# A rewritten prelude for an eight-core, two-layer decoder: token rows in two halves, scaling moved from POOL to DVE, norm roots moved from DVE to POOL

**Trace summary.** How to read it: one execution, slowest core, us unless ns; L and a number is a source line. 1 busy time by engine, 2 the same in 40 slices (tenths; PEclk the granted TensorE clock), 3 DMA queues, 4 the chain that set the end, 5 groups by cost and what they waited for, 6 DMA issues and landing times.

```text
span 433.8 us, 6197 instructions; the slowest of 8 cores (421.8 to 433.8 us)
## 1 busy us (share of the span) xinstructions
PE 377.2 (87%) x2075; PEld 281.3 (65%) x2075; DVE 312.5 (72%) x644; ACT 263.1 (61%) x582; POOL 209.3 (48%) x149
## 2 busy tenths in 40 slices
PE   5999749999999999888887948996879988998997
PEld 2443428877777778676774433775659777895675
DVE  1878926888988897998899899899863224636322
ACT  2467834667777776776676799797446244751221
POOL 7261998799899988999884000277000000000000
PEclk9988865788888887999996969899899789899999
DMA  7901032111111111120013004000677240000000
GB/s 201 301 7 54 2 97 48 50 48 50 49 51 48 54 53 43 54 88 6 1 27 169 2 15 180 0 2 5 264 248 286 73 196 0 2 2 0 0 2 12
DMA packets 6513, 30.20 MB, mean 70 GB/s; under 512 B 953, under 2 KB 1986, under 8 KB 5202
## 3 DMA queue, kind: packets, MB, share of 16 engines
q1 hardware_dynamic: 6482, 29.80, 20.3%
HBM read 29.60 MB, written 0.20 MB: 69 GB/s over the span
## 4 chain that ended last, share of the span: by engine, by line
PE 50%; DVE 17%; ACT 16%; issue 10%; DMA 4%; POOL 2%; SPq 0%; ACTq 0%; DVEq 0%; POOLq 0%
PE bank L1193 42%; ACT PR L541 4%; ACT bank L558 4%; PE bank L1323 3%; ACT sqj L577 2%; DMA CTXP<-ctxT_dram 2%; DVE PROD L932 2%; DMA QK<-wkv_dram 2%; DVE scan_mem L924 1%; ACT UD L659 1%; DVE stats L800 1%; PE bank L1416 1%; POOL QK L399 1%; ACT PROD L628 1%; PE bank L1517 1%
## 5 line engine op out<-in xcount | busy, mean ns | idle before, releaser
L416 POOL TENSOR_TENSOR Y<-Y,PROD 128x1024 f32<-128x1024 f32 x32 | 75.2, 2351 | 5.7 <-DVE PROD L932 5.7
L550 ACT ACTIVATE PT<-bank 128x256 f32<-128x256 f32 x64 | 31.5, 492 | 48.7 <-PE bank L1323 48.7
L1193 PE MATMUL bank<-sqj,QK 128*128 128x256 f32 (+1 forms) x128 | 42.2, 417 | 19.5 <-ACT PR L541 17.5
L1193 PEld LDWEIGHTS bank<-ATTN,PT 128*128 128x128 f32 x384 | 55.8, 219 | 2.9 <-issue 2.9
L1193 PE MATMUL bank<-ATTN,PT 128*128 128x17 f32 x384 | 54.5, 269 | 2.0 <-DVE XN L942 2.0
L915 DVE TENSOR_REDUCE mx<-bank 128x2 f32<-128x256 f32 x64 | 35.5, 556 | 26.5 <-PE bank L1193 26.5
L541 ACT ACTIVATE PR<-bank,mx 128x256 f32<-128x256 f32 (+1 forms) x128 | 46.8, 423 | 0.0
L1193 PE MATMUL bank<-sqj,QTO 128*128 128x256 f32 (+1 forms) x128 | 41.6, 412 | 0.0
L1193 PEld LDWEIGHTS bank<-sqj,QK 128*128 128x128 f32 x128 | 22.9, 221 | 28.8 <-issue 26.0
L558 ACT ACTIVATE bank<-UD,A 128x510 f32<-128x510 f32 x64 | 41.3, 680 | 0.0
L932 DVE TENSOR_TENSOR PROD<-scan_mem,bank 128x1024 f32<-128x1024 f32 x32 | 38.7, 1211 | 0.1
(11 more groups left out here) (302 smaller groups left out, 834.3 us busy)
## 6 DMA issues: line engine op xcount, KB each, us to landing
da_mem<-b_scratch SPq DMA_DIRECT2D x10, 512.0 KB, 3.8
QTC<-b_scratch SPq DMA_DIRECT2D x6, 512.0 KB, 3.8
WEA<-we_dram SPq DMA_DIRECT2D x4, 768.0 KB, 9.7
QK<-wkv_dram SPq DMA_DIRECT2D x1, 2048.0 KB, 7.6
WQ<-wq_dram SPq DMA_DIRECT2D x1, 2048.0 KB, 8.2
UD<-wo_dram SPq DMA_DIRECT2D x1, 2048.0 KB, 8.9
X<-x_dram SPq DMA_DIRECT2D x1, 1024.0 KB, 7.4
QK<-w_dram SPq DMA_DIRECT2D x1, 1024.0 KB, 11.2
```

The source lines that it names most:

```text
L416: pool.tensor_tensor(ys, ys, PROD[:, m % 2].rearrange("p (k b) l -> p k (b l)", k=KD), ALU.add).then_inc(ev("y_acc"), 1)
L550: act.activation(PT[:, u % 2, :, 0:nk, :], bank[2][:].rearrange("p (j k q) -> p j k q", j=2, k=2)[:, :, 0:nk, :], ACT.Copy).then_inc(ev("p ...
L1193: return pe.matmul(o, l, r, start=start, stop=stop)
```

**Starting point.**

- time, median of 2 runs: 447.63 us (446.71 to 448.55)
- profiled execution, its own time: 435.52 us
- span of the profile, slowest core (core 1): 433.8 us
- spans of all cores: 421.8 to 433.8 us
- granted TensorE clock by core: 0.869 (core 1) to 0.947

**Task.**

```python
# layer norm of x, then BitLinear projections: rows of x quantised to 8 bits, weights to -1, 0, 1
sw = 1.0 / jnp.clip(jnp.mean(jnp.abs(w)), 1e-05, None)
wq = jnp.clip(jnp.round(w * sw), -1.0, 1.0) / sw
sx = 127.0 / jnp.clip(jnp.max(jnp.abs(x), axis=-1, keepdims=True), 1e-05, None)
xq = jnp.clip(jnp.round(x * sx), -128.0, 127.0) / sx
y = jnp.einsum('bse,oe->bso', xq, wq)          # q, k, v
...
# state-space block on the context (256 channels, 16 states)
u = silu(conv(in_proj(ctx)) + conv_b)          # 4 taps
dt, B, C = split(x_proj(u), [8, 16, 16])
dt = softplus(dt_proj(dt) + dt_proj_b)         # computed as relu(v) + log(1 + exp(-|v|))
h[l] = exp(dt * A) * h[l-1] + (dt * u) * B;  y = sum_n C * h + D * u
```

**Modification.** x arrives in two halves of four tiles, with the context between them and the attention weights last. Each half is normalised and scaled for itself, and ScalarE rounds the first. The rows projected from the convolution are laid out in groups so that the scan's C rows and the time-step rows are carried as two fp32r parts (a high part by ScalarE, a low part by DVE); the time-step projection and the C rows then run as fp32r matmuls. Softplus is computed for each half by itself. DVE scales and masks the queries and scales the keys straight from PSUM; POOL does neither any more, and makes the D*u start of Y ahead of the scan. ScalarE's magnitudes of the two FFN weights move from the start into four places of the loop. The inverse root of each layer norm becomes one addition on DVE and one power on POOL; the roots of the cross-attention norms stay on DVE.

```diff
-            get("x", X[:])
+            get("xa", X[:, 0:T // 2, :])
             get("ctxT", CTX[:, :, TAPS - 1:])
+            get("xb", X[:, T // 2:, :])
+            get("own", own_[:])
+            get("dtw", dtw[:])
...
+            own(pool.memset(mhalf[:], -0.5))
+            def root(n, y, v):
+                pool.wait_ge(ev("var"), n)
+                pool.tensor_tensor(y, v, mhalf[:, 0:v.shape[-1]], ALU.pow).then_inc(ev("root"), 1)
...
+            own(pool.tensor_copy(DTWS[:], dtw[:]))
+            for group in (1, 3):
+                part = slice(2 * NS * group, 2 * NS * (group + 1))
+                pool.tensor_tensor(DTWS[part, :], dtw[part, :], DTWS[part, :].bitcast(F32), ALU.subtract
+                                   ).then_inc(ev("sel"), 1)
+                pool.wait_ge(ev("sel"), 2 + group // 2)
+            root(2, ny[:, hi], nv[:, hi])
...
-            for c in range(2):
-                cs = slice(c * 512, c * 512 + 512)
-                for k in range(KD):
-                    pool.wait_ge(ev("q_raw"), 2 * c + k + 1)
-                    own(pool.tensor_scalar(QTO[:, k, cs], QT[:, k, cs], own_[:, 7:8], 1.0, ALU.mult, ALU.mult))
-                    pool.tensor_scalar(QT[:, k, cs], QT[:, k, cs], own_[:, 6:7], 1.0, ALU.mult, ALU.mult
-                                       ).then_inc(ev("q_out0"), 1)
-                pool.wait_ge(ev("sbc"), c + 1)
-                for k in range(KD):
-                    pool.wait_ge(ev("k_raw"), 2 * c + k + 1)
-                    pool.tensor_tensor(KT[:, k, cs], KT[:, k, cs], SBC[:, cs], ALU.mult).then_inc(ev("k_out"), 1)
+            pool.wait_ge(ev("scales"), 1)
+            scale_w0(0)
+            scale_w0(1)
+            pool.wait_ge(ev("si"), 2)
+            pool.tensor_tensor(DIAG, identf[:].unsqueeze(1).broadcast_to([P, T, P]),
+                               si[:].unsqueeze(2).broadcast_to([P, T, P]), ALU.mult).then_inc(ev("diag"), 1)
+            scale_w0(2)
+            scale_w0(3)
+            rest = slice(2 * KD * D, 4 * KD * D)
+            pool.wait_ge(ev("w0_scaled"), 4)
+            own(pool.tensor_scalar(T2f[:, rest], T2f[:, rest], MAGIC + 1, MAGIC - 1, ALU.min, ALU.max))
+            pool.tensor_scalar(W0T[:, 2:4].rearrange("p j k o -> p (j k o)"), T2f[:, rest], -MAGIC, 1.0, ALU.add, ALU.mult
+                               ).then_inc(ev("w0t"), 1)
+            pool.wait_ge(ev("sbc_mm"), 2)
+            pool.wait_ge(ev("u"), 4)
+            for k in range(KD):
+                own(pool.tensor_scalar(Y[:, k, :], U[:, k, :], pch[:, k, TAPS + 1:TAPS + 2], 1.0, ALU.mult, ALU.mult))
...
-            pool.wait_ge(ev("dt_sum"), KD)
-            half = slice(TOK // 2, TOK)
-            pool.tensor_tensor(DTU[:, 0, half], DT[:, 0, half], U[:, 0, half], ALU.mult).then_inc(ev("dt_ready"), 1)
+            pool.wait_ge(ev("dt_ready"), 1)
+            scan_inputs(0)
             pool.wait_ge(ev("dt_ready"), 2)
-            scan_inputs(0)
             scan_inputs(1)
-            for k in range(KD):
-                own(pool.tensor_scalar(Y[:, k, :], U[:, k, :], pch[:, k, TAPS + 1:TAPS + 2], 1.0, ALU.mult, ALU.mult))
...
-            act.wait_ge(load["cf"], whole["cf"])
-            act.activation(U.rearrange("p k n -> p (k n)"), CF[:].rearrange("p k n -> p (k n)"), ACT.Abs,
-                           accum_out=absW[:, 4:5]).then_inc(ev("abs_w"), 1)
-            act.wait_ge(ev("abs_w"), 5)
-            act.wait_ge(load["cp"], whole["cp"])
-            act.activation(U.rearrange("p k n -> p (k n)"), CP[:].rearrange("p k n -> p (k n)"), ACT.Abs,
-                           accum_out=absW[:, 5:6]).then_inc(ev("abs_w"), 1)
-            act.wait_ge(ev("abs_w"), 6)
...
+                act.activation(XRH[:, c * 512:c * 512 + 512], bank[4 + 2 * c][:], ACT.Copy).then_inc(ev("x_hi"), 1)
+                act.activation(XRB[2 * NS:4 * NS, c * 512:c * 512 + 512], bank[4 + 2 * c][2 * NS:4 * NS, :], ACT.Copy
+                               ).then_inc(ev("b_out"), 1)
+            def round_x(tiles):
+                for t in tiles:
+                    act.wait_ge(ev("x_scaled"), t + 1)
+                    act.activation(XQ[:, t, :], XN[:, t, :], ACT.Copy, bias=-MAGIC).then_inc(ev("xq_act"), 1)
             def magnitudes(c):
-                act.wait_ge(ev("u"), 4)
+                act.wait_ge(ev(("xq_act", "xq")[c]), T // 2)
                 for k in range(KD):
                     act.wait_ge(ev("dt_mm"), 2 * c + k + 1)
-                    act.activation(T1[:, k, c * 512:c * 512 + 512], bank[5 + 2 * c - k][:], ACT.Abs,
-                                   bias=pch[:, k, TAPS + 2:TAPS + 3]).then_inc(ev("dt_abs"), 1)
-            act.wait_ge(ev("xq"), T)
+                    act.activation(TM[c][:, k, :], bank[5 + 2 * c - k][:], ACT.Abs, bias=pch[:, k, TAPS + 2:TAPS + 3]
+                                   ).then_inc(ev("dt_abs"), 1)
+            def exponential(c):
+                act.wait_ge(ev("dt_abs"), KD * (c + 1))
+                act.activation(TE[c], TM[c], ACT.Exp, scale=-1.0).then_inc(ev("dt_exp"), 1)
+            def logarithm(c):
+                act.wait_ge(ev("dt_exp"), c + 1)
+                act.activation(TL[c], TE[c], ACT.Ln, bias=onesf[:, 0:1]).then_inc(ev("dt_ln"), 1)
+            def token_scales(c):
+                act.wait_ge(ev("sbc_mm"), c + 1)
+                act.activation(SBC[:, c * 512:c * 512 + 512], bank[2 + c][:], ACT.Copy).then_inc(ev("sbc"), 1)
+            conv_out(0, 0)
+            act.wait_ge(load["w0"], whole["w0"])
+            w0_magnitude(0)
+            w0_magnitude(1)
+            conv_out(0, 1)
+            w0_magnitude(2)
+            w0_magnitude(3)
             x_rows(0)
+            round_x(range(T // 2))
+            conv_out(1, 0)
+            magnitudes(0)
             act.wait_ge(ev("xq_t"), 1)
             act.activation(XQT[:, 0, :], bank[0][:].bitcast(BF16), ACT.Copy).then_inc(ev("xqt"), 1)
+            conv_out(1, 1)
+            token_scales(0)
+            token_scales(1)
+            exponential(0)
             x_rows(1)
-            magnitudes(0)
-            for c in range(2):
-                act.wait_ge(ev("sbc_mm"), c + 1)
-                act.activation(SBC[:, c * 512:c * 512 + 512], bank[2 + c][:], ACT.Copy).then_inc(ev("sbc"), 1)
             magnitudes(1)
-            act.wait_ge(ev("dt_abs"), 4)
-            act.wait_ge(ev("w0t"), 4)
-            act.activation(T2, T1, ACT.Exp, scale=-1.0).then_inc(ev("dt_exp"), 1)
+            exponential(1)
             act.activation(A2[:], pch[:, :, TAPS + 3:], ACT.Exp).then_inc(ev("a_exp"), 1)
-            for i in range(4):
-                act.wait_ge(ev("qk_mm0"), 4 + i + 1)
-                act.activation(KT[:, i % 2, i // 2 * 512:i // 2 * 512 + 512], bank[i][:], ACT.Copy, scale=swi[:, 1:2]
-                               ).then_inc(ev("k_raw"), 1)
-            act.wait_ge(ev("dt_exp"), 1)
-            for k in range(KD):
-                act.activation(T3[:, k, :], T2[:, k, :], ACT.Ln, bias=onesf[:, 0:1]).then_inc(ev("dt_ln"), 1)
+            logarithm(0)
+            logarithm(1)
...
+            def ffn_magnitude(i):
+                part = slice(i * KD * F // PIECES, (i + 1) * KD * F // PIECES)
+                act.wait_ge(load["cf"], whole["cf"])
+                for j, raw in enumerate((CF, CP)):
+                    act.wait_ge(ev("abs_w"), 4 + 2 * i + j)
+                    act.activation(absJ[1], raw[:].rearrange("p k n -> p (k n)")[:, part], ACT.Abs,
+                                   accum_out=absW[:, 4 + 2 * i + j:5 + 2 * i + j]).then_inc(ev("abs_w"), 1)
...
+                if g in (6, 10, 14, 18):
+                    ffn_magnitude(g // 4 - 1)
...
+            def variance(n, v, src):
+                dve.tensor_scalar(v, src, EPS, None, ALU.add).then_inc(ev("var"), 1)
+                dve.wait_ge(ev("root"), n)
+            def deviations(n, tiles):
                 ts = slice(tiles[0], tiles[-1] + 1)
-                own(inverse_root(mv[:, ts, 1], 1.0, EPS, 1.0, nv[:, ts], ny[:, ts], nt[:, ts], ni[:, ts]))
+                variance(n, nv[:, ts], mv[:, ts, 1])
...
-            sums(range(T))
-            deviations(range(T))
-            normalise("ln0", range(T))
+            first, second = halves
+            dve.wait_ge(load["xa"], whole["xa"])
+            sums(first)
+            deviations(1, first)
+            normalise("ln0", first)
+            dve.wait_ge(ev("ln0"), T // 2)
+            row_maxima(XN, first)
+            dve.wait_ge(load["xb"], whole["xb"])
+            sums(second)
+            dve.tensor_scalar(nv[:, T // 2:], mv[:, T // 2:, 1], EPS, None, ALU.add).then_inc(ev("var"), 1)
+            row_scales(first)
+            scale_rows(XN, first)
+            dve.wait_ge(ev("root"), 2)
+            normalise("ln0", second)
+            dve.wait_ge(ev("ln0"), T)
+            row_maxima(XN, second)
+            row_scales(second)
             dve.wait_ge(ev("mean_mm"), 1)
```

(186 more changed lines are left out.)

243 lines of the change are left out of this document (102 added, 141 removed).

**Outcome.** New time over old: 1.044, so slower.

The changed kernel takes 467.81 us (median of 11 runs, 463.54 to 474.76), against 447.88 us for the kernel before (10 runs, 444.23 to 449.28). The ratio is 1.044, with a 95% interval of 1.041 to 1.047: slower by 20 us.

The account below looks back on a forecast made before the run. The prediction took DVE and POOL to bound the scan's start, and seven roots to lie on the last-ending chain. Prelude -3, loop magnitudes +1.5 and roots -7.5 made -9 us of 447.63: 438.5 us, range 429 to 448.

Parts of the forecast that it names:

- The prelude's step: Before the loop: DVE's work about the same, ending near 56 us, first scan at 59 to 61, some 6 us earlier; 3 credited.
- strongest way to a slower end: DVE idles in the new prelude, last time steps pass 60 us, ACT insertions stall the loop; slow POOL powers: 453 us.
- this exponential would hardly move: Prelude: first attention exponential, at 63.98 us before, stays about there, as value rows wait for last keys, then twelve clock-keeping matmuls.
- The magnitudes: In the loop: ACT gains 3.8 us of FFN magnitudes plus eight accumulator reads, has some slack; charged 1 to 2 us.
- The roots: Behind the loop: each layer-norm root falls from 2.0 to about 0.8 us; seven on the last-ending chain save about 7.5.

**Why the prediction was wrong.**

The prediction said 438.5 us, faster by 9; measured were 467.8 against 447.9, slower by 20. All three terms of its sum missed, the first by its sign and the other two by size. It split the gain into 3 us from the prelude, less 1.5 for the magnitudes of the FFN weights in the loop, plus 7.5 from the roots of the layer norms.

**The main cause: two placements.** The change put the FFN magnitudes into four places of the loop on ScalarE, and it put one short DVE operation, the low part of the first projected rows, behind the whole quantisation of the second half of x. With both taken back the kernel takes 440.3 us beside 441.5 of the kernel before on the same chip (ratio of the medians 0.997, where the changed kernel has 1.044), and the loop ends at 223 us instead of 244 to 251. With only the magnitudes taken out of the loop the ratio was 1.019, with only the order of the prelude mended (the low part, and TensorE's last convolution ahead of its transposes) 1.027. Two medians of one and the same kernel differed by up to 1%.

**The prelude's step had the wrong sign: 3 us of gain forecast, a loss measured.** The prediction took DVE's work up to the last time steps as about the same and as done in a row, ending near 56 us, and let the first scan come at 59 to 61 us. It ended at 65.4, and the scan came at 77.05. The waits were left out: the low part, whose input was ready at 19.8 us, was made at 30.4, TensorE stood idle for 8.7 us before the time-step projection, and DVE then for 9.05 us before the first exponential. Moving the low part and one convolution ahead brought the first scan from 77.56 to 66.45 on core 0; with the magnitudes out of the loop the same moves brought the loop's end from 236.4 to 223.0 us, 13 us. The work was short too: DVE was busy for 46.7 us up to the last time steps, against 41.4 before. Two groups that ran while POOL was busy make 5.1 us of the difference: four normalisations took 3.99 us where four later ones took 1.38, and four scalings 3.62 us where the first four took 1.14. The prediction did name an idle DVE in the new prelude, with stalls in the loop, as its strongest way to a slower end, and priced it too low, at 453 us.

**Even the repaired order would not have given the forecast.** With both placements mended the time steps are complete at 54.3 us on core 0, 1.6 us earlier than on that core before, and the first scan runs at 64.62, 1.4 us earlier and not 6. DVE has the maxima of the third attention unit ahead of that scan in its program, and those wait behind value rows, 24 clock-keeping matmuls (4.15 and 2.75 us) and scores. The kernel before shows the same order, which the prediction and the description ahead of it left out of what holds the first scan up; there the third unit's scores waited for the first attention exponential at 63.98 us (core 1):

```profile
64.73 0.77 PE L1193 MATMUL bank<-sqj,QK 128*128 128x128 f32 x2 [5.50 <-ACT PR L541]
...
66.28 0.42 DVE L915 TENSOR_REDUCE mx<-bank 128x2 f32<-128x256 f32 x1 [8.89 <-PE bank L1193]
```

The prediction held both that this exponential would hardly move and that the scan would come at 59 to 61 us; with the third unit's maxima ahead of the scan and its scores behind that exponential, the second could not come without the first. A sum over DVE ended where another engine's chain set the start.

**The magnitudes were mis-sized: 1.5 us forecast, 13 us measured.** With the prelude mended, taking them out of the loop moved the loop's end from 235.8 to 223.0 us on one chip; with the prelude as it was, the end came 8 and 15 us earlier than in two profiles of the changed kernel on other chips. ScalarE was only about 70% busy in the loop, and that was taken for slack. But a head unit passes from TensorE to DVE to ScalarE and back, and each of the four places holds ScalarE for 1.6 us (1.2 of magnitudes, 0.4 of accumulator reads), 6.5 us in all. Around the first place on core 4, TensorE is busy for 1.92 of 4 us, and its granted clock falls with it: from 1.00 to 0.57 in the next 4 us, 0.62 to 0.68 from 100 to 130 us with stretches at 0.50 (the lower of its two levels, 1.2 GHz), and back to 1.00 after the last place. With both placements taken back the same core, on another chip, stayed at 0.90 to 1.00 there. Two steps of the loop took 13.1 to 14.8 us on core 0 instead of 10.3. How much of the extra time is the delay and how much the clock was not measured apart.

**The roots were mis-sized: 7.5 us forecast, about 2 measured.** Each was to save 1.2 us. The prediction put a root with its hand-overs at 0.8 us by a guess ("a small POOL operation"), and no run shows that. A power of 128x4 takes 1.01 us on POOL; one root of the changed kernel, on POOL and on DVE:

```profile
331.49 1.01 POOL L373 TENSOR_TENSOR ny<-nv,mhalf 128x4 f32<-128x4 f32 x1 [5.54 <-DVE nv L844]
```

```profile
331.25 0.16 DVE L844 TENSOR_SCALAR nv<-mv 128x4 f32<-128x4 f32 x1
332.54 1.38 DVE L854 TENSOR_SCALAR XN<-X,mv,ny 128x256 f32<-128x256 f32 x4 [1.13 <-POOL ny L373]
```

That is 1.29 us from start to start where the ten DVE steps took 1.99, so 0.7 us for a root, and by that estimate 5.6 us for the eight behind the loop. The cores showed 197 us turned to 194.5 at the high clock and 214 to 212 at the low; where the other 3 us went was not followed. In the kernel before with this part alone the time did not move (ratio of the medians 1.002).

**What is not a cause.** In the first profiles the part behind the loop took 10 to 16 us longer on six of eight cores, at a mean granted clock of 0.81 to 0.82 where the kernel before had 0.91 to 0.95. It looks like an effect of the change. But on another chip the kernel before spent 212 to 215 us there on every core, at 0.80 to 0.82, and the changed kernel with its roots on DVE 211 to 216 us on six. Both kernels show both levels. The Trainium skill, "TensorE: Matmul & The Clock Gate", section "Seeing it yourself", says that a peak-current limiter holds a whole die at 13/16 of the clock when three of its cores run dense matmuls. The steady 0.81 agrees with that share; the extent does not, since in several profiles two neighbouring cores of a die sat low and the other two high (with only the order mended, cores 0 and 1 took 212 us behind the loop, and cores 2 and 3 about 195). What puts a pair of cores on one level or the other stays open.

**What to carry to other kernels.**

An engine that is 70% busy in a chain of hand-overs has no slack for 1.6 us in one piece: put such work where the timeline shows the engine waiting for something else, here the prelude. When operations are put in order by hand, look for the short one that another engine waits for and set it right behind its input; a sum of one engine's work is only a lower bound until each wait in it has been followed to its releaser, and until the operations ahead of the one that is to come earlier have been read off its program. And profile the kernel before more than once, on the same chip, before a longer stretch far from the edit is put down to the edit.

**What the runs showed that was not expected.**

TensorE's granted clock behind the loop differs from core to core in one execution of one program: in the changed kernel it has a mean of 0.81 to 0.82 on six cores and 0.93 on two, with stretches of 50 us at 0.97 and at 0.81, worth 17 us here (194.5 and 212).

A DVE operation can be held up by a POOL operation at the same time. The normalisation of one tile, 24 times in the changed kernel, and its neighbour of the same form (tile view: least, median and largest ns):

```profile
L854 DVE TENSOR_SCALAR XN<-X,mv,ny x24: 404/407/1987, 10.4 to 333.5; 128x256 f32<-128x256 f32 x24
...
L873 DVE TENSOR_SCALAR XN<-XN,sx x16: 323/348/1975, 18.3 to 258.4; 128x256 f32<-128x256 f32 x16
```

The first four of L854 on core 3 take 3.99 us, from 10.40 to 14.39, and only they are that slow, while POOL writes its selection matrix from 10.35 to 12.25 and prepares the time-step weights behind it. The Trainium skill, "SBUF — State Buffer", section "Who interferes with whom", says that DVE's two-port modes and POOL exclude each other for a whole instruction; 1987 ns beside a POOL operation of 1900 agrees. Four scalings (L873) took 3.62 us from 23.01 us on, while POOL scaled weights and built the diagonal of the row scales, and 1.14 us at 18.31, before that. So work moved to POOL next to a DVE chain can cost DVE more than it saves.
